# First layer of the routed experts: one run over two PSUM banks in place of one run a bank

**Profiler page.** How to read it: one execution, slowest core, us unless ns; L and a number is a source line. 1 busy time by engine, 2 the same in 40 slices (tenths; PEclk the granted TensorE clock), 3 DMA queues, 4 the chain that set the end, 5 groups by cost and what they waited for, 6 DMA issues and landing times. The chain is left out here.

```text
span 3088.3 us, 39156 instructions
## 1 busy us (share of the span) xinstructions
PE 2609.3 (84%) x9508; PEld 1678.3 (54%) x9508; DVE 1777.8 (58%) x4151; ACT 907.5 (29%) x1799; POOL 1949.8 (63%) x1892
## 2 busy tenths in 40 slices
PE   4527999999999999999979971999999999940397
PEld 3415656665666666665545630666666666630165
DVE  5767555655556566656644005665555545454688
ACT  2212333333333333333223330333333333300321
POOL 6377645565567777877770007777777777777255
PEclk9857999999999999999999995999999999965699
DMA  7563544445444555555542237555556455443332
GB/s 250 114 185 88 147 135 141 130 142 153 146 138 141 155 164 154 151 154 153 159 139 82 76 131 247 149 155 158 148 152 187 140 150 150 142 123 102 113 126 70
DMA packets 257283, 443.01 MB, mean 143 GB/s; under 512 B 51178, under 2 KB 148066, under 8 KB 257186
## 3 DMA queue, kind: packets, MB, share of 16 engines
q0 software_dynamic: 84608, 232.41, 28.5%
q1 hardware_dynamic: 136626, 176.53, 16.7%
q10 hardware_dynamic: 35952, 33.04, 3.1%
HBM read 275.36 MB, written 166.45 MB: 143 GB/s over the span
## 5 line engine op out<-in xcount | busy, mean ns | idle before, releaser
L810 POOL DMA_INDIRECT gat_rows<-h_table,idx x799 | 902.3, 1129 | 421.4 <-issue 231.4
L1441 POOL DMA_INDIRECT rel_rows<-transformed,rel_idx x799 | 757.2, 948 | 476.1 <-issue 469.2
L1054 PE MATMUL bank<-tr_wr,tr_xt 128*128 128x512 f32 x1568 | 727.4, 603 | 38.1 <-ACT tr_row L903 33.2
L1054 PEld LDWEIGHTS bank<-tr_wr,tr_xt 128*128 128x128 f32 x1568 | 294.6, 192 | 329.8 <-issue 278.3
L1019 PE MATMUL bank<-mo_xt,mo_w 128*128 128x256 f32 (+1 forms) x1600 | 431.9, 393 | 15.1 <-ACT mo_ht L894 13.5
L903 ACT ACTIVATE tr_row<-bank 128x512 f32<-128x512 f32 x392 | 233.9, 598 | 674.8 <-PE bank L1054 660.0
L1496 PE MATMUL bank<-ex_xt,ex_w 128*128 128x512 f32 x896 | 420.6, 596 | 8.4 <-ACT ex_ht L1572 6.9
L1637 DVE SCALAR_TENSOR_TENSOR bank<-rel_rows,rel_now,bank 128x256 f32<-128x256 f32 x823 | 403.1, 490 | 40.3
L1505 PE MATMUL bank<-ex_w,ex_ht 128*128 128x256 f32 x1792 | 421.4, 380 | 0.0
L1505 PEld LDWEIGHTS bank<-ex_w,ex_ht 128*128 128x128 f32 x1792 | 341.4, 191 | 130.0 <-issue 93.8
L1037 PE MATMUL bank<-mo_w,mo_ht 128*128 128x256 f32 x1568 | 369.4, 381 | 4.3 <-ACT mo_ht L894 4.3
(11 more groups left out here) (295 smaller groups left out, 2240.6 us busy)
## 6 DMA issues: line engine op xcount, KB each, us to landing
transformed<-tr_row SPq DMA_DIRECT2D x392, 256.0 KB, 2.2
ys<-ex_y ACTq DMA_DIRECT2D x224, 128.0 KB, 2.0
gat_rows<-h_table,idx POOLq DMA_INDIRECT x799, 2.9
rel_rows<-transformed,rel_idx POOLq DMA_INDIRECT x799
ex_w<-L_ffn_W SPq DMA_DIRECT2D x16, 512.0 KB, 11.1
ff_ye<-ys SPq DMA_DIRECT2D x14, 512.0 KB, 7.4
h_table<-hrow SPq DMA_DIRECT2D x49, 132.0 KB, 2.5
records<-xa SPq DMA_DIRECT2D x49, 132.0 KB
```

Of the source, the lines that this page charges most:

```text
L810: pool.indirect_dma_start(out=rows[:, column(u, j), :], out_offset=None, in_=p.h_table[:], in_offset=bass.IndirectOffsetOnAxis(ap=idx[u][: ...
L1054: ins = pe.matmul(p.bank[6 + c % 2][:], xt2[:, k, u * P:(u + 1) * P], wr[:, k, m * CW:(m + 1) * CW], start=(k == 0), stop=(k == KD - 1))
L1441: pool.indirect_dma_start(out=rows[:, column(u, j), :], out_offset=None, in_=p.transformed[:], in_offset=bass.IndirectOffsetOnAxis(ap=idx[ ...
```

**Timings so far.**

| what | value |
|---|---|
| time, median of 3 runs | 3080.68 us (3079.93 to 3081.81) |
| span of the profiled execution | 3088.3 us |
| TensorE matmul (PE) busy, whole span | 2609.3 us, 84% |
| VectorE, ScalarE, GpSimd busy | 1777.8, 907.5, 1949.8 us |
| mask matmuls (L1013): 256 columns, and 128 columns | 384, and 16 |
| ReLU of one block (L894) | 400 of 465 ns |
| waits of TensorE from 330 to 1860 us that the chunks met | 38.1 us, the longest 22.5 us |

**Computes.**

```python
def _L0_ffn_ref(x, router_w, router_b, W1, b1, W2, b2):   # 6250 nodes, D=256, E=32, H=64
    xf = x.reshape(-1, D)
    logits = xf @ router_w.T + router_b
    idx = jnp.argmax(logits, axis=-1)
    h = jnp.einsum('nd,ndh->nh', xf, jnp.take(W1, idx, axis=0)) + jnp.take(b1, idx, axis=0)
    h = jax.nn.relu(h)
    out = jnp.einsum('nh,nhd->nd', h, jnp.take(W2, idx, axis=0)) + jnp.take(b2, idx, axis=0)
    return jax.nn.relu(out).reshape(x.shape)
...
x = x + _L0_gnn_ref(_layernorm(x), edge_index, ...)          # graph attention
x = x + _L0_ffn_ref(_layernorm(x)[None], ...)[0]             # the change acts here
x = x + _L1_gnn_ref(_layernorm(x), L1_gnn_weight, ...)       # 16 relations: x @ weight[r], gathered and summed
x = x + _L1_ffn_ref(_layernorm(x)[None], ...)[0]
```

**Change tried.** Four runs a pair take two banks each. TensorE does the float32 units of the first block of both banks, then the four masks, then the units of the second blocks. It waits for the ReLUs of both banks that were filled before. ScalarE takes its ReLUs and its copies of chunks by twos in the same order, and the second layer and chunks follow by twos behind a run.

```diff
--- before.py
+++ after.py
@@ -939,11 +939,13 @@
                     one_hot(i - 2)
                 chunk(i - 4, EARLY_T)
                 roots(i)
-                for k in range(BANKS):
-                    relus(i - 2, k)
-                    if EARLY_T + 1 + k < LATE_T:
-                        chunk(i - 4, EARLY_T + 1 + k)
-                    if k == BANKS // 2 - 1 and width(i) == 2:
+                for k in range(0, BANKS, 2):
+                    for j in (k, k + 1):
+                        relus(i - 2, j)
+                    for j in (k, k + 1):
+                        if EARLY_T + 1 + j < LATE_T:
+                            chunk(i - 4, EARLY_T + 1 + j)
+                    if k == BANKS // 2 - 2 and width(i) == 2:
                         exps(i, 1, 2 * i + 1)
                 turned_copy(i - 1, x_turned, xt, copied)
                 for c in range(LATE_T, 2 * CHUNKS_T):
@@ -1005,26 +1007,31 @@
                 if n:
                     if k == 0:
                         pe.wait_ge(hot_ready, g + 1)
-                    at_least(pe, relued, g * BANKS + k - 1)
-                    to = [p.bank[2 + k % 2][:, h * PT:h * PT + n * P] for h in range(2)]
-
-                    def mask(h):
-                        b = 2 * k + h
-                        return pe.matmul(to[h], other[:].rearrange("o e h -> o (e h)")[:, b * P:(b + 1) * P], nots[:, 0:n * P],
+                    at_least(pe, relued, g * BANKS + k)
+
+                    def to(j, h):
+                        return p.bank[2 + j % 2][:, h * PT:h * PT + n * P]
+
+                    def mask(j, h):
+                        b = 2 * j + h
+                        return pe.matmul(to(j, h), other[:].rearrange("o e h -> o (e h)")[:, b * P:(b + 1) * P], nots[:, 0:n * P],
                                          start=(h == 1), stop=(h == 0))
 
-                    def units(h):
-                        b = 2 * k + h
+                    def units(j, h):
+                        b = 2 * j + h
                         for kd in range(KD):
-                            ins = pe.matmul(to[h], w1[:, kd, b * P:(b + 1) * P], xt[:, kd, 0:n * P],
+                            ins = pe.matmul(to(j, h), w1[:, kd, b * P:(b + 1) * P], xt[:, kd, 0:n * P],
                                             start=(h == 0 and kd == 0), stop=(h == 1 and kd == KD - 1))
                         return ins
 
-                    units(0)
-                    mask(0)
-                    mask(1)
-                    ins = units(1)
-                    ins.then_inc(hidden, 1)
+                    for j in (k, k + 1):
+                        units(j, 0)
+                    for j in (k, k + 1):
+                        for h in range(2):
+                            mask(j, h)
+                    for j in (k, k + 1):
+                        ins = units(j, 1)
+                        ins.then_inc(hidden, 1)
 
             def outof(g, k):
                 n = width(g)
@@ -1060,13 +1067,14 @@
                     chunk(g - 2, c)
                 one_turn(g)
                 chunk(g - 2, EARLY_T)
-                for k in range(BANKS):
+                for k in range(0, BANKS, 2):
                     into(g, k)
-                    if k >= 2:
-                        outof(g, k - 2)
-                    if EARLY_T + 1 + k < LATE_T:
-                        chunk(g - 2, EARLY_T + 1 + k)
-                    if k == BANKS // 2 - 1:
+                    for j in (k, k + 1):
+                        if k >= 2:
+                            outof(g, j - 2)
+                        if EARLY_T + 1 + j < LATE_T:
+                            chunk(g - 2, EARLY_T + 1 + j)
+                    if k == BANKS // 2 - 2:
                         turn1(g + 1)
                 for c in range(LATE_T, LATE_T + 1):
                     chunk(g - 2, c)
```

**Predicted.** TensorE was taken to set the pace; 4 x 0.27 = 1.08 us a pair over 23 pairs gives 25 us, nearly all at the end: 3055 us, 8 times in 10 between 3049 and 3067.

**After the run.** Faster: a run takes 0.62% less time than it did.

The changed kernel takes 3063.68 us (median of 4 runs, 3059.18 to 3064.84) against 3081.24 us (4 runs, 3079.93 to 3081.94). The medians are 17.6 us apart; the ratio of the runs is 0.9938, 95% interval 0.9924 to 0.9952, which is 19 us (15 to 23) less. The two profiled executions span 3088.3 and 3062.2 us, 26 us apart; the one of before was a long one (its timed runs end at 3081.94), and a second profile of the same kernel, used further down, spans 3081.3 us.

A forecast was written before the change was run, and what follows sets the result against it.

The forecast's parts named there:

- TensorE sets the pace of the phase, and nothing else is near its limit: Between 330 and 1000 us TensorE is busy 668.66 of 670 us, the other engines 234 to 392; shortening its sequence shortens the phase.
- What is saved is half of the changes between float32 and bf16: In TensorE's runs, no matmul goes away; two banks in one run pay the type change once, 4.48 us becoming 4.21.
- matmuls as short as the masks can't cover the float32 weights behind them: Behind the masks of a run: given, with the first mask's late start, as reason for the 0.27 us.
- 0.27 us for each way in and out, 1.08 us a pair: What is left of a one-bank run of 2.24 us after float32 1.73 and masks 0.24; four runs a pair save 1.08.
- 23 pairs give this in full: Of 24 pairs, the first one or two wait for the attention and give little; with 23 the sum is 25 us.
- The new waits for two ReLUs are covered: Some 1.7 to 1.9 us of ScalarE before a run, covered by two chunks of 1.7 us each and second-layer groups.
- The feared loss of one ReLU pair at three runs of each pair: ScalarE's second ReLU comes late, TensorE waits 0.93 us each: 67 us lost against 25 saved, 3123 us; slower 0.05.

**Why the prediction came out right in the time, and where its reasons missed.**

**The main cause.** The forecast was 3055 us, 25 us less than before, with a range from 3049 to 3067 us; the kernel took 3063.7 us, 19 us less. The change saves 0.30 us at each of four ways a pair into the mask matmuls and back, because there the matmuls go from 128 rows of contraction to 32 and back, and the next weights are then not loaded ahead: a mask's load begins 0.01 us before its matmul over 32 rows, and 0.22 us before it over 128. Filling the masks up to 128 rows with zeros, in the old order, took that cost away at all eight places: a pair fell from 62.98 to 60.62 us and the kernel to 3039.7 us. The same filling on the changed kernel gave 60.60 us a pair and 3041.0 us, so the runs of two banks save nothing else that shows.

**TensorE sets the pace of the phase, and nothing else is near its limit: right for nineteen of 24 pairs.** From 330 to 1000 us it was busy for 668.7 of 670 us before and 668.5 after, and what left its sequence left the pair. In three later pairs something else sets the pace, as told below.

**What is saved is half of the changes between float32 and bf16: wrong in its cause, right in its count.** The ways out of float32 matmuls and back were counted rightly, but the type was not what they cost for. That the count fitted is luck: every change of type in these runs is also a change of rows. With masks still bf16, over 128 rows, a run of one bank took 1.95 us, all of it matmuls. Nor was it that matmuls as short as the masks can't cover the float32 weights behind them: with the same short masks over 128 rows the next float32 matmul starts 0.21 us after the first of two masks, as soon as both are through. The trace of the kernel before held a hint to keep the two apart: four float32 matmul instructions over 32 rows among float32 ones over 128 take 1.05 us there instead of 0.86, with no change of type (rows at the end).

**0.27 us for each way in and out, 1.08 us a pair: slightly too small.** Measured 0.30 us and 1.19 us a pair (62.98 to 61.79). The term was what is left of a run of 2.24 us without its float32 matmuls, 1.73, and its two masks. Each mask was taken as 0.12 us, the distance of two masks of 32 rows; over 128 rows the two take 0.21 us together, and 2.24 - 1.73 - 0.21 = 0.30 us.

**23 pairs give this in full: too many.** Nineteen did, 17 in a row and the last two: 19 x 1.19 = 22.6 us. The three pairs between them are paced by the attention's gathers, with waits of ScalarE for scores of up to 24 us, and did not become shorter: 230.8 us after the change, against 230.4 us in the first profile of before and 227.7 us in the second. The two pairs at the start, until the attention is ahead, gave nothing that stands out (115.2 us together, against 117.2 and 115.0). With the second profile the sum is 22.6 - 3.1 = 19.5 us, and the spans of these two executions differ by 19.1 us. Whether the 3.1 us come from the change stays open, as two executions of the same kernel differ by 2.7 us there.

These waits stood in the profile before, where TensorE stood idle for 38.1 us ahead of chunks, 33.2 us of them until ScalarE had copied a bank free, 22.5 us at the longest, and the forecast did not place them among the pairs. Its two misses also pull in opposite directions, which is luck: the forecast's 1.08 us over 19 pairs would have been 20.5 us, and the measured 1.19 us over 23 pairs 27.4 us.

**The new waits for two ReLUs are covered: right.** With the new order and its waits in place, but the masks apart again, the kernel took 3084.5 us against 3084.4 (ratio 1.0003, 0.9993 to 1.0013). The feared loss of one ReLU pair at three runs of each pair did not come.

**What to carry to other kernels.**

Where TensorE sets the pace, compare the distance of starts with what the matmuls alone take, and look at when the weight loads begin: a load that starts with its matmul instead of one matmul earlier is paid for. Here the mask's load lasts 0.09 us and a float32 one 0.19, together 0.28 us, near the 0.30 us that a way in and back costs. Group matmuls of few rows together, or fill their operands up with zeros to the rows of their neighbours, which here saved over twice as much as the grouping (42 us against 19) and made it needless. Count a saving only over the stages in which that engine ends last, by the length of each stage and not by the engine's share in one of them.

**What the runs showed of the hardware.**

Weight loads are pulled ahead between float32 and bf16 matmuls of 128 rows (0.22 us ahead of the matmul), and not between 32 and 128 rows (0.01 us). The Trainium skill, page "TensorE: Matmul & The Clock Gate", section "Step-by-step: what each phase is for", says that TensorE pulls a load ahead of running matmuls when the row groups (strips of 32 rows) don't conflict or when it goes into the background weight buffer. This trace agrees in that loads are pulled ahead among matmuls on the same 128 rows, by 0.22 us; it does not show which weights they go to. The same page, section "The mechanism", says that a load overlaps running matmuls only when the row group differs. Here loads ran ahead on the same 128 rows, by 0.22 us, and did not between 128 rows and 32 of these, so the two differ, and the measurement decides. Matmuls on row groups that share no row were not tried.

A mask over 128 rows is no longer than one over 32: two of them take 0.21 us, while two over 32 rows start 0.12 us apart. The same page, section "Why this matters for your kernels", says that a matmul over 32 rows takes the time of one over 128; the trace agrees.

Going between 32 and 128 rows seems to cost in float32 alike. In the kernel with filled masks, the bias of the second layer still contracts over 32 rows, in float32:

```profile
1030.30 3.62 PE L1037 MATMUL bank<-mo_w,mo_ht 128*128 128x256 f32 x16
1033.85 1.12 PE L1042 MATMUL bank<-mo_b,mo_ones 32*128 32x256 f32 x4
1034.90 3.70 PE L1054 MATMUL bank<-tr_wr,tr_xt 128*128 128x512 f32 x8
1038.44 0.60 PE L974 MATMUL bank<-ident,tr_xn 128*128 128x128 f32 x4
```

The kernel before has the same place:

```profile
1003.40 3.62 PE L1037 MATMUL bank<-mo_w,mo_ht 128*128 128x256 f32 x16
1006.95 1.13 PE L1042 MATMUL bank<-mo_b,mo_ones 32*128 32x256 f32 x4
1008.00 3.70 PE L1054 MATMUL bank<-tr_wr,tr_xt 128*128 128x512 f32 x8
1011.54 0.60 PE L974 MATMUL bank<-ident,tr_xn 128*128 128x128 f32 x4
```

In both, sixteen instructions take 3.55 us instead of 2 x 1.73, the four of 32 rows 1.05 us instead of 0.86, and the eight behind them 3.54 us, where eight of the same shape behind a run of two banks in the changed kernel took 3.43. This was read from the traces only and not tried by itself.
